# PSUM banks handed out in consumer order, and the product of probabilities and values moved between the third and the fourth score product

## The diff under test

PSUM is handed out as two rings. What ScalarE reads (scores, and the products xnT, maxT, ctxnT, v0, v1) takes banks 4, 5, 7 in turn; what VectorE reads (maximum products, and ctxT, out, q, qrot, k, krot, count) takes the pairs of banks 0-1 and 2-3 in turn; bank 6 keeps the context. A product waits only for its bank's last reader, and for the data it reads. TensorE's order within a step is now three score and maximum pairs, PV of the step before, the fourth pair, and then all other products; some of those move to other steps. ScalarE takes all four exponentials first, then the context, then the others. VectorE's normalization of four row tiles is spread over steps 12 to 15. Score banks for the last sequence are no longer four. The diff is cut to its core; the waits of the other engines are rewritten to the new semaphores in the same way.

```diff
 USES = [
-    (0, "A", "xnT", 2), (1, "A", "maxT", 1), (2, "A", "ctxT", -1), (2, "B", "v0", 2), (3, "A", "ctxnT", -1),
-    (4, "A", "out", -1), (4, "B", "v1", 2), (5, "A", "maxT", 2), (6, "A", "ctxT", 0), (9, "A", "maxT", 3),
-    (10, "A", "ctxT", 1), (10, "B", "q", 2), (11, "A", "qrot", 2), (11, "B", "k", 2), (12, "A", "krot", 2),
-    (13, "A", "maxT", 4), (14, "A", "ctxT", 2),
+    (0, "xnT", 2), (1, "maxT", 1), (2, "ctxT", -1), (3, "ctxnT", -1), (3, "v0", 2), (4, "out", -1),
+    (5, "maxT", 2), (6, "ctxT", 0), (7, "q", 2), (8, "qrot", 2), (9, "maxT", 3), (10, "ctxT", 1), (11, "k", 2),
+    (12, "krot", 2), (13, "maxT", 4), (14, "ctxT", 2), (14, "count", 0), (15, "v1", 2),
 ]
...
+BY_ACT = ("xnT", "maxT", "ctxnT", "v0", "v1")
+PROJECT = ("xnT", "v0", "v1", "q", "qrot", "k", "krot")
+LATE_AT = {8: ("late0", "late1"), 11: ("late_g",)}
...
+ACT_BANKS = (4, 5, 7)
+CTX_BANK = 6
...
+def uses(b, s):
+    if b == -1:
+        when = {7: PROJECT}
+        own = [u for u in USES if u[1] in when.get(s, ()) or u[1] not in PROJECT and u[0] == s]
+        own.sort(key=lambda u: PROJECT.index(u[1]) if u[1] in PROJECT else -1)
+    else:
+        own = [u for u in USES if u[0] == s]
+    return [u[1:] for u in own if active(b, *u[1:])]
+def enumerate_entries():
+    act, dve = {}, {}
+    for b in range(-2, B + 1):
+        for s in range(STEPS if b < B else 5):
+            for half in (0, 1):
+                for j in (2 * half, 2 * half + 1):
+                    if 0 <= b < B:
+                        act[(b, "score", s, j)] = len(act)
+                if 0 <= GROUPS * b + s // NT + 2 < GROUPS * B:
+                    dve[(b, "max", s, half)] = len(dve)
+            for kind, rel in uses(b, s):
+                to = act if kind in BY_ACT else dve
+                to[(b, kind, rel)] = len(to)
+            if b == -1:
+                for kind in LATE_AT.get(s, ()):
+                    act[(b, kind)] = len(act)
+    return act, dve
+ACT_ENTRIES, DVE_ENTRIES = enumerate_entries()
...
-        ps_s = ps[:, 0:2, :]
-        ps_m = ps[:, 2:6, :]
-        ps_ctx = ps[:, 6, :]
-        ps_misc = ps[:, 7, :]
+        ps_ctx = ps[:, CTX_BANK, :]
...
-        def wide(b, s):
-            return b == B - 1 and s >= 2 * NT
-        def score_bank(b, s, j):
-            return ps[:, j if wide(b, s) else j % 2, :]
+        def done(b, key, d, exact=False):
+            n = entry(b, *key)
+            if isinstance(d, int):
+                return n + 1
+            table, per = ((ACT_ENTRIES, ACT_PER_BATCH) if (b, *key) in ACT_ENTRIES else (DVE_ENTRIES, DVE_PER_BATCH))
+            assert all(0 <= n + per * k - table[(b + k, *key)] <= 2 * (not exact) for k in range(0, LOOPED, 2))
+            return at(n + 1, per, d)
+        def act_bank(b, *key):
+            return ps[:, ACT_BANKS[entry(b, *key) % len(ACT_BANKS)], :]
+        def dve_banks(b, *key):
+            first = 2 * (entry(b, *key) % 2)
+            return ps[:, first:first + 2, :]
+        def wait_act_bank(eng, b, key, d):
+            if entry(b, *key) >= len(ACT_BANKS):
+                wait(eng, act_emptied, done(b, key, d, exact=True) - len(ACT_BANKS))
+        def wait_dve_banks(eng, b, key, d):
+            if entry(b, *key) >= 2:
+                wait(eng, dve_emptied, done(b, key, d, exact=True) - 2)
...
+            def shared(b, kind, rel, d):
+                key = (kind, rel)
+                if kind in BY_ACT:
+                    wait_act_bank(pe, b, key, d)
+                    out_ = act_bank(b, *key)
+                else:
+                    wait_dve_banks(pe, b, key, d)
+                    out_ = dve_banks(b, *key)[:, 0, :]
+                if kind in ("v0", "v1") and entry(b, *key) - len(ACT_BANKS) < entry(b, "xnT", 2):
+                    pe.wait_ge(act_emptied, done(b, ("xnT", 2), d))
+                if kind in ("q", "qrot", "k", "krot"):
+                    wait(pe, act_emptied, done(b, ("xnT", 2), d))
...
-                if b < 0 and kind in FIRST_BANK and kind != "xnT":
-                    pe.wait_ge(misc_emptied, ORDER[(b, "xnT", 2)] + 1)
-                elif ORDER[(b, kind, rel)] > 0:
-                    pe.wait_ge(misc_emptied, n)
...
                 def score(j):
-                    n = 4 * (STEPS * b + s) + j
                     if not live:
                         return
-                    if wide(b, s) and not wide(b, s - 1) and j >= 2:
-                        pe.wait_ge(max_found, 2 * STEPS * B)
-                    elif wide(b, s - 1):
-                        pe.wait_ge(probs_made, n - 3)
-                    elif n >= 2:
-                        pe.wait_ge(probs_made, at(n - 1, 4 * STEPS, d))
+                    key = ("score", s, j)
+                    wait_act_bank(pe, b, key, d)
                     h = G * g + j
                     own = rows_of(h % 2, ROWS + MTERMS)
-                    nc.tensor.matmul(score_bank(b, s, j), k_st[par][own, h // 2, kb * P:(kb + 1) * P],
+                    nc.tensor.matmul(act_bank(b, *key), k_st[par][own, h // 2, kb * P:(kb + 1) * P],
                                      q_st[par][own, h // 2, :],
-                                     start=True, stop=True).then_inc(scores_made, 1)
+                                     start=True, stop=True).then_inc(act_filled, 1)
                 def maxima(half, hh):
                     if not find:
                         return
                     pr, qb = divmod(2 * kb + half, NT)
-                    m = 2 * (NT * grp + kb) + half
-                    if m >= 2 and hh == 1:
-                        pe.wait_ge(max_found, at(m - 1, 2 * STEPS, d))
+                    key = ("max", s, half)
+                    if hh == 1:
+                        wait_dve_banks(pe, b, key, d)
                     own = rows_of(hh, ROWS)
-                    last = nc.tensor.matmul(ps_m[:, 2 * half + hh, :],
+                    last = nc.tensor.matmul(dve_banks(b, *key)[:, hh, :],
                                             q_st[mb][own, 2 * mg + pr, qb * P:(qb + 1) * P],
                                             k_st[mb][own, 2 * mg + pr, :], start=True, stop=True)
                     if hh == 0:
-                        last.then_inc(max_scores, 1)
-                score(0)
-                maxima(0, 1)
-                score(1)
-                maxima(0, 0)
-                for u in uses(b, s, "A"):
-                    shared(b, u, d)
-                score(2)
-                maxima(1, 1)
-                score(3)
-                maxima(1, 0)
-                if (b, s) == (-1, 11):
-                    late_router()
-                n = STEPS * b + s - 1
-                if 0 <= n < STEPS * B:
-                    pb, ps_ = (b if s else b - 1) % 2, (s - 1) % STEPS
+                        last.then_inc(dve_filled, 1)
+                def values():
+                    n = STEPS * b + s - 1
+                    if not 0 <= n < STEPS * B:
+                        return
+                    of, ps_ = (b if s else b - 1), (s - 1) % STEPS
                     pg, pk = ps_ // NT, ps_ % NT
-                    pe.wait_ge(probs_made, at(4 * (n + 1), 4 * STEPS, d))
+                    wait(pe, act_emptied, done(of, ("score", ps_, 3), d))
                     if pk == 0 and n >= NT:
                         pe.wait_ge(ctx_copied, at(n // NT, GROUPS, d))
                     if pk == 0 and pg == 0:
                         pe.wait_ge(v_placed, at(n // STEPS + 1, 1, d))
                     for j in range(G):
-                        last = nc.tensor.matmul(ps_ctx[32 * j:32 * j + 32, :], v_st[pb][:, pk, G * pg + j, :],
+                        last = nc.tensor.matmul(ps_ctx[32 * j:32 * j + 32, :], v_st[of % 2][:, pk, G * pg + j, :],
                                                 probs[:, 4 * (ps_ % 2) + j, :], start=(pk == 0), stop=(pk == NT - 1))
                     last.then_inc(pv_done, 1)
-                for u in uses(b, s, "B"):
-                    shared(b, u, d)
+                score(0)
+                maxima(0, 1)
+                score(1)
+                maxima(0, 0)
+                score(2)
+                maxima(1, 1)
+                values()
+                score(3)
+                maxima(1, 0)
+                for kind, rel in uses(b, s):
+                    shared(b, kind, rel, d)
+                if b == -1:
+                    for kind in LATE_AT.get(s, ()):
+                        late(kind)
...
                 def exps(j0, j1):
+                    if not live:
+                        return
                     for j in range(j0, j1):
                         n = 4 * (STEPS * b + s) + j
+                        key = ("score", s, j)
                         if j % 4 == 0 and n >= 8:
                             act.wait_ge(pv_done, at(n // 4 - 1, STEPS, d))
-                        act.wait_ge(scores_made, at(n + 1, 4 * STEPS, d))
-                        nc.scalar.activation(probs[:, n % 8, :], score_bank(b, s, j), ACT.Exp,
```

(160 more changed lines are left out.)

95 lines of the change are left out of this document (35 added, 60 removed).

## The computation

```python
xn = layernorm(x)                                  # 8 x 512 x 128
q, k, v = xn @ W_Q.T, xn @ W_K.T, xn @ W_V.T       # 16 heads of 8
q, k = q*cos + rotate_half(q)*sin, k*cos + rotate_half(k)*sin
attn = softmax(q @ k.T / sqrt(8))
x = x + (attn @ v) @ W_O.T
w, idx = top_k(softmax(xn @ Wg.T), 2)
x = x + sum_k w[k] * W2[idx[k]] @ (silu(W1[idx[k]] @ xn) * (W3[idx[k]] @ xn))
```

## Where the time went without the edit

| | before |
|---|---|
| median of 3 executions | 725.79 us |
| range | 723.15 to 731.5 us |
| the profiled execution | 715.97 us, span 714.2 us |
| mean granted clock of TensorE | 0.924 of full |

### Its profile

One profiled execution on the slowest core, in us unless ns is written; L12 is line 12 of the kernel. 1 busy time (PEld: TensorE's weight loads), 2 busy tenths in 40 slices (PEclk: granted clock), 3 DMA queues, 4 the chain that ended last, 5 costly groups with the idle time before them and its releaser, 6 DMA issues.

```text
span 714.2 us, 13298 instructions
## 1 busy us (share of the span) xinstructions
PE 583.4 (82%) x3580; PEld 258.7 (36%) x3581; DVE 493.7 (69%) x874; ACT 398.9 (56%) x845; POOL 256.9 (36%) x404
## 2 busy tenths in 40 slices
PE   4346898989868888898778888578899999999783
PEld 2212222322222232232122222112488888888522
DVE  6966688678847878878998888368544444444375
ACT  1101776676746677678467687367544444444481
POOL 4331005104200610510436765773034444444341
PEclk9855899899979999999999999599999999999996
DMA  6452051270325216212024125110122212222184
GB/s 168 141 168 75 2 100 57 61 154 10 106 73 98 89 66 121 73 55 82 2 95 145 49 98 142 61 52 23 38 61 56 58 56 59 59 55 57 34 224 127
DMA packets 62853, 58.04 MB, mean 81 GB/s; under 512 B 6108, under 2 KB 58844, under 8 KB 61260
## 3 DMA queue, kind: packets, MB, share of 16 engines
q1 hardware_dynamic: 58488, 48.62, 25.7%
q0 software_dynamic: 4320, 8.89, 3.8%
HBM read 28.78 MB, written 28.32 MB: 80 GB/s over the span
## 4 chain that ended last, share of the span: by engine, by line
PE 56%; DVE 13%; ACT 8%; issue 7%; DMA 6%; POOL 6%; SPq 2%; DVEq 0%; ACTq 0%; POOLq 0%
PE ps L622 12%; PE ps L589 11%; PE ps L546 9%; PE ps L643 7%; POOL slots L1222 6%; DVE negm L909 5%; ACT probs L715 5%; PE ps L497 3%; PE ps L632 3%; PE ps L559 3%; DMA k_st<-terms 2%; ACT ctx_sb L755 2%; DMA q_st<-mrow 1%; SPq L387 1%; DVE rope_a L894 1%
## 5 line engine op out<-in xcount | busy, mean ns | idle before, releaser
L909 DVE TENSOR_REDUCE negm<-ps 128x2 f32<-128x1024 f32 x256 | 310.0, 1221 | 99.5 <-PE ps L559 96.6
L715 ACT ACTIVATE probs<-ps 128x512 f32<-128x512 f32 x512 | 281.9, 598 | 150.7 <-PE ps L546 140.9
L546 PE MATMUL ps<-q_st,k_st 51*128 51x512 bf16 x512 | 175.5, 403 | 40.4 <-ACT probs L715 27.0
L559 PE MATMUL ps<-k_st,q_st 48*128 48x512 bf16 x512 | 173.5, 416 | 14.1 <-DVE negm L909 14.1
L589 PE MATMUL ps<-probs,v_st 128*32 128x512 f32 x1024 | 144.0, 636 | 2.2 <-ACT ctx_sb L755 1.3
L546 PEld LDWEIGHTS ps<-q_st,k_st 51*128 51x128 bf16 x512 | 36.4, 94 | 208.4 <-ACT probs L715 163.1
L1244 POOL DMA_INDIRECT results<-v_stage,y_to x71 | 68.2, 961 | 109.1 <-DVE v_stage L1074 106.4
L622 PE MATMUL ps<-w_sb,xn 128*128 x284 | 95.8, 460 | 0.0
L1164 POOL CAST msplit<-negm 128x16 bf16<-128x16 f32 x32 | 6.9, 214 | 244.3 <-DVE negm L909 244.3
L1081 DVE TENSOR_TENSOR parts<-rest,ps 128x352 f32<-128x352 f32 x71 | 37.0, 521 | 79.0 <-PE ps L622 78.1
L777 ACT COPY parts<-ps 128x256 f32<-128x256 f32 x71 | 26.5, 373 | 86.9 <-PE ps L632 86.9
(11 more groups left out here) (152 smaller groups left out, 550.3 us busy)
## 6 DMA issues: line engine op xcount, KB each, us to landing
terms<-parts SPq DMA_DIRECT2D x16, 384.0 KB, 2.7
q_st<-terms SPq DMA_DIRECT2D x16, 384.0 KB
k_st<-terms SPq DMA_DIRECT2D x16, 384.0 KB
slots<-blank SPq DMA_DIRECT2D x12, 387.0 KB, 7.3
xt<-slots SPq DMA_DIRECT2D x71, 64.5 KB, 1.8
terms<-parts SPq DMA_DIRECT2D x16, 256.0 KB, 3.0
w_sb<-in_w SPq DMA_DIRECT2D x16, 176.0 KB
x_sb<-in_x SPq DMA_DIRECT2D x8, 256.0 KB, 5.0
```

Of the source, the lines that this page charges most:

```text
L546: nc.tensor.matmul(score_bank(b, s, j), k_st[par][own, h // 2, kb * P:(kb + 1) * P], q_st[par][own, h // 2, :], start=True, stop=True).the ...
L559: last = nc.tensor.matmul(ps_m[:, 2 * half + hh, :], q_st[mb][own, 2 * mg + pr, qb * P:(qb + 1) * P], k_st[mb][own, 2 * mg + pr, :], start ...
L715: nc.scalar.activation(probs[:, n % 8, :], score_bank(b, s, j), ACT.Exp, scale=float(HD) ** -0.5).then_inc(probs_made, 1)
L909: nc.vector.tensor_reduce(negm[:, g % 2, qb, 2 * pr:2 * pr + 2], ps_m[:, 2 * half:2 * half + 2, :], axis=AX.X, op=ALU.max, negate=True).th ...
```

## Expected

VectorE was taken as the bound: 5 us gained of each 50 over about 300 us of attention steps, 30 us, with 2 us back; 725.8 less 28 is about 698 us, 8 times in 10 between 678 and 722.

## Timing with the edit

Change in run time: +1.4%.

The changed kernel takes 732.35 us (727.26 to 738.43, 13 executions) against 723.67 (716.41 to 731.5, 13 executions) measured beside it: 1.0145 times as long, 95% interval 1.011 to 1.0179. It is slower, by 8.7 us at the medians. The ratio leaves out executions in a slower state, seen at a lower clock, and so isn't exactly that of the medians. The forecast was 698.

The account below looks back on a forecast made before the run.

Parts of the forecast that it names:

- the single bank's turns between engines: Attention steps: q, qrot, k, krot no longer wait for VectorE to empty one bank ahead of the next; no size of its own.
- PV's wait falls where its probabilities are already there: Attention steps: a third score bank lets ScalarE work through PV, whose inputs are then ready; no size of its own.
- strongest way to the other side: Attention steps: VectorE's ring and mid-step PV add 0.3 us to each of 100 steps, clock falls: about 755 us; slower 0.12.
- What is left as the bound is VectorE: Attention steps: VectorE's 41.84 us of work at 93% busy makes 45 us of each 50, gaining 5 us.
- The 30 us of that term: About 300 us of attention steps (100 to 400 us), gaining 5 us of each 50: 30 us.
- the small terms: Prologue and last steps lose banks of their own: 2 us back, taken off the gain.
- The prologue was to lose time: Prologue: loses its own banks for projections; 2 us back together with the last steps.
- The nine last steps: Last steps: lose their four score banks; 2 us back together with the prologue.
- The steps in which GpSimd sends rows: Steps with GpSimd's sends: no gain, as 64 sends of 971 ns hold TensorE to 25.36 us busy of 40.
- the other half of the feared way: VectorE's two pairs of banks: its products there hold up the next maxima; part of the 755 us case, slower 0.12.

## Afterwards

### Why the prediction was wrong

The main cause of the slower time is the place of PV, the product of probabilities and values. The changed kernel took 732.35 us; with nothing but PV put back behind all four score and maximum pairs it took 704.62, 0.9744 of the kernel before, so its place costs 28 us, more than the 18 us by which the rest of the change is faster. It costs this because a step then closes through a slow reader: PV 0.99 us, the rest of the fourth pair 0.37, the second row maximum 1.24, the next fill of its banks 0.39, and only behind that, in TensorE's order, the next PV: 3.06 us with the gaps. That is a plain step, one with no other product than the transposed maxima, in the sequences outside the kernel's loop; before, such a step took 2.94 us there and 2.88 in the loop. Cutting the second row maximum in half made the kernel 18 us faster (714.38 us), cutting the first one by the same amount 4 us (728.33 us), which is not clear of noise. A second, smaller cause is the extra semaphore waits: without them, and with PV still in the middle, the kernel took 723.34 us, as long as before but not faster.

The steps of the forecast of 698 us:

- That the single bank's turns between engines cost time, and that rings would give it back: borne out as a whole, not apart. With PV's old place the rest of the change made the kernel 18 us faster, and 23 us (699.78 us) when the extra waits were left out as well. How much of it comes from the rings and how much from the moved products was not measured.
- "PV's wait falls where its probabilities are already there": the failed step. The sentence is about PV's own inputs; what counted was what comes behind PV. The fourth score and the last maximum product can't start until PV ends, 1 us later, and their readers then release the banks that the next step's third pair, and so the next PV, needs. No term of the sum had this. Where a product for VectorE is in the ring, PV also waits for its reader: a looped step with a transposed context took 3.88 us, and 3.13 with PV last. The prediction's strongest way to the other side did name the cause (PV in the middle delays the fourth pair), at 0.3 us a step, beside a lower clock. It was given a small chance; the plain unlooped step grew by 0.11 us over before and stood 0.31 us above what the same kernel reaches with PV last (2.74 us). The clock was not lower on average, 0.926 against 0.924, but in the fifth sequence, where VectorE also routes, it was 0.88 against 1.00, and that sequence took 69.0 us against 58.8. There the maximum product, PV and the rest of the fourth pair (0.39, 0.99 and 0.37 us) stood one after another between the reader of another product and the second reduction, and at the lower clock a PV took 1.86 us. How much of the 10 us the clock cost, and how much the order, is open; with PV last the sequence took 61.3 us at 0.94.
- Not in the forecast at all: the rewritten waits. Each wait on a register's value on TensorE, ScalarE and VectorE got a second wait, 960 more semaphore instructions executed. Without them the changed kernel took 723.34 us, 9 us less, and looped plain steps fell from 3.20 to 3.06 us. With PV last the same edit was worth 5 us at the medians, but there the intervals of the two runs overlap.
- "What is left as the bound is VectorE" at 93% busy, 5 us of each 50: too much even with PV in its old place. With PV last VectorE was busy 43.06 us of 50 in the stretch from 250 to 300 us, 86%: PV, the copy of the maxima, an exponential and a score still close a plain step at 2.74 to 2.96 us, above the 2.44 us of two reductions. The 30 us of that term measured 18 to 23, with the small terms in it.
- The prologue was to lose time; the first PV came 4 us earlier instead. The nine last steps, which have three banks for scores instead of four, cost about 2 us, as said.
- The steps in which GpSimd sends rows were to gain nothing. They didn't lose either: the sequence with most of the sends took 61 to 65 us in every variant, and the sends, 0.96 us and a gap of 0.30 each, make up 4 to 6% of the whole span in the chain that ended last, in one variant 1%.

That VectorE's own products, now in the ring of its maxima, hold the maxima up was the other half of the feared way. By itself it didn't make the kernel slower, since the same rings with PV last are faster than before; together with PV in the middle it did, in the steps with a transposed context. What it costs with PV last was not measured apart.

This fence is the changed kernel's busy time in one stretch of 50 us (columns: stretch, length, then busy us with counts of PE, PEld, DVE, ACT, POOL, then granted clock, DMA share, GB/s), and shows the trap in reading it:

```profile
250.00:300.00 50.00, 45.57 (x275) 15.45 (x275) 37.69 (x39) 34.13 (x67) 6.04 (x23) 1.00 0.38 97
```

And the same stretch with PV last:

```profile
250.00:300.00 50.00, 46.49 (x294) 15.91 (x295) 43.06 (x47) 35.51 (x72) 13.03 (x26) 1.00 0.38 100
```

TensorE's busy time is all but the same; its count of matmuls (275 against 294) and VectorE's busy time (37.69 against 43.06) tell which kernel moves faster.

### What to carry to other kernels

Before you move a long matmul within an engine's order, write down the closed chain around it: which operands and banks released by other engines must come between one instance and the next, and which of those engines' inputs are issued only behind it. Put the long matmul behind the last product that a slow reader waits for, so that the readers work while it runs; when its inputs are early, that is no reason to issue it early. When waits are rewritten, compare the number of executed instructions, as an extra wait in front of every matmul is not free where the chain passes through it.

### What the runs showed of the hardware

An instruction with a second semaphore wait ahead of it reacted later than the same one without: from the end of the reduction to the start of the matmul that waited for it 0.14 us against 0.05, and from the end of a matmul to the start of the reduction 0.09 us against 0.02, though the second semaphore, which counts a load at the kernel's start, had long had its value. The second waits were instructions of their own, with a median of 51 ns in the weight-load queue of TensorE (552 of them in the changed kernel, 62 without the second waits), 17 ns on ScalarE (381 and 77) and 21 ns on VectorE (214 and 48). The Trainium skill ("Perfetto Trace Analysis", Identifying Dependency Chains) says that instructions that wait on several engines may have semaphore instructions inserted ahead of them with the additional conditions; the trace agrees, as the three differences add up to the 960 between 14346 executed instructions with the second waits and 13386 without.

Near the loop's turn at about 200 us ScalarE's queue stalls, 5.73 us of "issue" in the chain of the kernel before and 6.48 in the changed one. A second stall followed, of 3.01 us in the changed kernel and 2.81 to 3.74 in every other run with the second waits; it was 2.06 us in the changed kernel without them and 1.54 in the kernel before. The profile also shows 30 and 33 packets on the two queues that carry instructions instead of 20 and 25; without the second waits these were 20 and 26 again. That the longer program made the second stall longer fits this but was not tested by itself. The first stall took 5.9 to 6.5 us with the second waits and 5.92 and 6.79 us without, so they don't explain its length.
